# Four cosine-row buffers, copies two blocks ahead of the exponential, last mixes ahead of the low parts

## The diff under test

There are four cosine-row buffers instead of two, at free addresses, and the start credits of `index_done` and `exp_done` grow from 2 to 4 with them. ScalarE copies blocks 0 and 1 first, and then block j + 2 ahead of the exponential of block j. `IN_LOOP` becomes 9: nine blocks of cosines stand ahead of the first plain units, so two fewer units fall into the rounds and two more behind them. In the last part VectorE mixes tile 5 and takes the variances of tile 4 ahead of the first low parts, and the variances of tile 5 come two low parts sooner; ScalarE writes `z_hi` of tile 4 ahead of the first high part, and the x1 column copies come one unit sooner.

```diff
@@ -50,8 +50,9 @@
 BANKS = 8
 TOP = 3
 GATHERS = 10
+COS_ROWS, AHEAD = 4, 2
 PLAIN = 16
-IN_LOOP = 8
+IN_LOOP = 9
 POOL_MIXES = range(12, 20)
 POOL_X1 = (0, 1, 2, 4, 5)
 CREDIT = 1
@@ -144,7 +145,7 @@
         y_rows = at("y_rows", 0, N)
 
         unit_hi, unit_lo = at("unit_hi", 12, N, F32R), at("unit_lo", 24, N, F32R)
-        cos_rows = [at(f"cos_rows{i}", 36 + 12 * i, N) for i in range(2)]
+        cos_rows = [at(f"cos_rows{i}", kb, N) for i, kb in enumerate((36, 48, 113, 125))]
         gather = cols(at("gather", 60, GATHERS * TOP * P)[:, :])
         exp_dump = at("exp_dump", 75, N, BF16)
 
@@ -205,7 +206,7 @@
 
         start_values = {
             lo_kept: RAWS, chunk_used: SPLITS,
-            corr_turned: CREDIT, corr_kept: CREDIT, tanh_done: SLOTS, probs_used: PROBS, index_done: 2, exp_done: 2,
+            corr_turned: CREDIT, corr_kept: CREDIT, tanh_done: SLOTS, probs_used: PROBS, index_done: COS_ROWS, exp_done: COS_ROWS,
             gate_ready: CREDIT, k0_lo: CREDIT, kv_ready: CREDIT, y0_kept: CREDIT, y0_cols: CREDIT, att_kept: CREDIT,
             x1_turned: CREDIT, x1_cols: CREDIT, a_turned: CREDIT, a_cols_kept: CREDIT, a_lo_kept: CREDIT,
             h_staged: CREDIT, h_turned: CREDIT, h_lo_kept: CREDIT, row_out: CREDIT,
@@ -417,7 +418,7 @@
 
 
             def gathers_of(j):
-                pool.wait_ge(index_done, 2 + j + 1)
+                pool.wait_ge(index_done, COS_ROWS + j + 1)
                 if j >= GATHERS and j - GATHERS < POOL_MIXES[0]:
                     pool.wait_ge(mix_last_step, TOP * ((j - GATHERS) // BPT + 1))
                 for k in range(TOP):
@@ -674,18 +675,21 @@
 
                         act.wait_ge(index_done, j + 1)
                         act.wait_ge(exp_done, j + 1)
-                    copy(cos_rows[j % 2][:, n * TW:(n + 1) * TW], bank(cos_bank(u))).then_inc(cos_kept, 1)
+                    copy(cos_rows[j % COS_ROWS][:, n * TW:(n + 1) * TW], bank(cos_bank(u))).then_inc(cos_kept, 1)
 
             def cos_exp(j):
                 act.wait_ge(cos_kept, TILES * (j + 1))
-                act.wait_ge(exp_done, j + 2)
-
-                act.activation(exp_dump[:, :], cos_rows[j % 2][:, :], ACT.Exp,
+                act.wait_ge(exp_done, COS_ROWS + j)
+
+                act.activation(exp_dump[:, :], cos_rows[j % COS_ROWS][:, :], ACT.Exp,
                                accum_out=exp_sum[:, j:j + 1]).then_inc(exp_done, 1)
 
             act.wait_ge(side_done, job_f(1, 0) + 3)
+            for j in range(AHEAD):
+                cos_copies(j)
             for j in range(BLOCKS):
-                cos_copies(j)
+                if j + AHEAD < BLOCKS:
+                    cos_copies(j + AHEAD)
                 if j % BPT == 1 and j > BPT:
                     diff_exp(j // BPT - 1)
                 cos_exp(j)
@@ -694,7 +698,7 @@
             top_exp(TILES - 1)
             diff_exp(TILES - 1)
 
-            act.wait_ge(index_done, 2 + BLOCKS)
+            act.wait_ge(index_done, COS_ROWS + BLOCKS)
 
             def high_unit(s):
                 wait_unit(act, s)
@@ -750,14 +754,13 @@
                 if what == "a" and b == 0 and c == 11:
                     x1_cols_of(tau)
 
+            x1_hi_of(4)
             for s in range(FIRST_SPLIT, UNITS):
                 high_unit(s)
-                if s == FIRST_SPLIT + SPLITS - 1:
-                    x1_hi_of(4)
                 if s == FIRST_SPLIT + 6:
                     x1_hi_of(5)
                 for tau in range(TILES - 1):
-                    if s == x1_turn_unit(tau) + SPLITS:
+                    if s == x1_turn_unit(tau) + SPLITS - 1:
                         x1_cols_of(tau)
                     if s == a_unit(tau) + SPLITS - 3:
                         a_stage_of(0, tau)
@@ -1393,7 +1396,7 @@
             def shares(q):
 
                 nonlocal steps
-                dve.wait_ge(exp_done, 2 + BPT * (q + 1))
+                dve.wait_ge(exp_done, COS_ROWS + BPT * (q + 1))
                 r = exp_sum[:, BPT * q:BPT * (q + 1)]
                 dve.reciprocal(r, r).then_inc(weight_step, 1)
                 dve.wait_ge(weight_step, steps + 1)
@@ -1439,11 +1442,11 @@
 
             def top_of(j):
                 dve.wait_ge(cos_kept, TILES * (j + 1))
-                dve.max(top_v[:, j * 8:(j + 1) * 8], cos_rows[j % 2][:, :]).then_inc(top_done, 1)
+                dve.max(top_v[:, j * 8:(j + 1) * 8], cos_rows[j % COS_ROWS][:, :]).then_inc(top_done, 1)
 
             def index_of(j):
                 dve.wait_ge(top_done, j + 1)
-                dve.max_index(top_i[:, j * 8:(j + 1) * 8], top_v[:, j * 8:(j + 1) * 8], cos_rows[j % 2][:, :]).then_inc(
+                dve.max_index(top_i[:, j * 8:(j + 1) * 8], top_v[:, j * 8:(j + 1) * 8], cos_rows[j % COS_ROWS][:, :]).then_inc(
                     index_done, 1)
 
             mixes = 0
@@ -1503,13 +1506,13 @@
 
             shares(TILES - 1)
             weights(TILES - 1)
+            mix_rows(TILES - 1)
+            x1_variances(4)
             low_unit(FIRST_SPLIT)
             low_unit(FIRST_SPLIT + 1)
-            mix_rows(TILES - 1)
-            x1_variances(4)
+            x1_variances(5)
             low_unit(FIRST_SPLIT + 2)
             low_unit(FIRST_SPLIT + 3)
-            x1_variances(5)
 
 
             def a_cols_of(b, tau):
```

## What the kernel has to compute

```python
# _L0_gnn_ref, behind two tanh-attention blocks that leave x as (3072, 128)
fenzi = x @ x.T
fl = jnp.sqrt(jnp.sum(x * x + 1e-06, axis=1, keepdims=True))
cos_sim = jax.nn.softmax(fenzi / (fl @ fl.T), axis=-1)
top_v, top_i = jax.lax.top_k(cos_sim, TOPK)          # TOPK = 3
cw = jax.nn.softmax(top_v, axis=-1)
neighbor_sess = jnp.sum(cw[..., None] * x[top_i], axis=1)

# the whole
x = _layernorm(x + _L0_gnn_ref(x, adj, ...), axis=-1)   # called x1 below
x = _layernorm(x + _L1_gnn_ref(x, adj, ...), axis=-1)   # two Chebyshev layers, K = 3:
#   Tx1 = L @ x;  Tx2 = 2.0 * (L @ Tx1) - x             # L is adj, 3072 x 3072
```

## Where the time went without the edit

| | |
|---|---|
| time, median of 3 (lowest to highest) | 1306.2 us (1305.41 to 1306.82) |
| profiled execution, its own time | 1304.43 us |
| its span | 1302.7 us |
| mean granted TensorE clock | 0.981 |
| PE busy | 1248.7 us (96%) |
| ACT busy | 820.8 us (63%) |
| DVE busy | 697.7 us (54%) |
| POOL busy | 168.9 us (13%) |

### One profiled run, no edit

One profiled execution on the slowest core, in us unless ns is written; L12 is line 12 of the kernel. 1 busy time (PEld: TensorE's weight loads), 2 busy tenths in 40 slices (PEclk: granted clock), 3 DMA queues, 4 the chain that ended last, 5 costly groups with the idle time before them and its releaser, 6 DMA issues.

```text
span 1302.7 us, 17630 instructions
## 1 busy us (share of the span) xinstructions
PE 1248.7 (96%) x6030; PEld 782.7 (60%) x6030; DVE 697.7 (54%) x801; ACT 820.8 (63%) x945; POOL 168.9 (13%) x194
## 2 busy tenths in 40 slices
PE   9999999999999999999998599997899999999996
PEld 8777744444444444444446355553688778888774
DVE  4787510000000001111118999994589889888996
ACT  4676646555655565655548677771577777777773
POOL 0210000000000000000003444464200000000332
PEclk9999999999999999999998799999899999999998
DMA  7988300000001000000006155559478989999992
GB/s 248 349 289 284 126 1 1 1 1 1 1 1 49 1 1 9 9 9 9 1 9 219 27 147 153 158 156 308 150 259 297 313 312 330 335 330 323 311 321 110
DMA packets 66167, 193.93 MB, mean 149 GB/s; under 512 B 7424, under 2 KB 11264, under 8 KB 65984
## 3 DMA queue, kind: packets, MB, share of 16 engines
q1 hardware_dynamic: 62112, 184.51, 41.2%
q0 software_dynamic: 2704, 6.03, 1.7%
q10 hardware_dynamic: 1296, 2.62, 0.6%
HBM read 189.99 MB, written 3.15 MB: 148 GB/s over the span
## 4 chain that ended last, share of the span: by engine, by line
PE 86%; DVE 7%; issue 2%; DMA 2%; ACT 1%; POOL 1%; POOLq 0%; DVEq 0%; ACTq 0%; SPq 0%
PE ps L942 20%; PE ps L935 17%; PE ps L797 9%; PE ps L795 9%; PE ps L796 9%; PE ps L805 5%; PE ps L1076 2%; DVE top_v L1442 2%; PE ps L1078 2%; DVE top_i L1446 2%; PE ps L1077 2%; PE ps L822 1%; DMA raw_front<-in_adj_t 1%; DVE plane_x L1464 1%; PE ps L951 1%
## 5 line engine op out<-in xcount | busy, mean ns | idle before, releaser
L612 ACT ACTIVATE probs<-ps 128x1024 f32<-128x1024 f32 x288 | 271.5, 1031 | 150.1 <-PE ps L935 150.1
L1187 DVE TENSOR_TENSOR lo_cheb<-raw_cheb,hi_cheb 128x1024 fp32r<-128x1024 f32 x216 | 261.9, 1238 | 54.7 <-ACT hi_cheb L504 50.2
L504 ACT ACTIVATE hi_cheb<-raw_cheb 128x1024 fp32r<-128x1024 f32 x216 | 226.8, 1058 | 95.0 <-PE ps L797 61.5
L942 PE MATMUL ps<-probs,v_rows 128*64 128x512 f32 x1152 | 262.9, 598 | 0.0
L942 PEld LDWEIGHTS ps<-probs,v_rows 128*64 128x64 f32 x1152 | 76.3, 136 | 149.5 <-issue 124.4
L935 PE MATMUL ps<-q_hi,k_hi 64*128 64x512 f32 x576 | 122.9, 421 | 0.0
L795 PE MATMUL ps<-hi_cheb,a_hi 128*128 128x512 f32 x288 | 118.2, 411 | 0.1
L935 PE MATMUL ps<-q_hi,k_lo 64*128 64x512 f32 x576 | 114.4, 390 | 0.0
L935 PE MATMUL ps<-q_lo,k_hi 64*128 64x512 f32 x576 | 113.9, 390 | 0.0
L797 PE MATMUL ps<-hi_cheb,a_lo 128*128 128x512 f32 x288 | 112.6, 391 | 0.0
L796 PE MATMUL ps<-lo_cheb,a_hi 128*128 128x512 f32 x288 | 112.4, 390 | 0.0
(11 more groups left out here) (166 smaller groups left out, 1824.4 us busy)
## 6 DMA issues: line engine op xcount, KB each, us to landing
raw_cheb<-in_adj_t SPq DMA_DIRECT2D x264, 512.0 KB, 5.0
raw_front<-in_adj_t SPq DMA_DIRECT2D x72, 512.0 KB, 5.0
adj_kept<-in_adj_t SPq DMA_DIRECT2D x6, 512.0 KB, 10.9
x_rows_s<-in_x_rows SPq DMA_DIRECT2D x6, 256.0 KB, 4.2
plane_x<-in_x_cols SPq DMA_DIRECT2D x6, 256.0 KB, 5.9
plane_x<-in_x_rows ACTq DMA_DIRECT2D x1, 1536.0 KB, 6.4
y_scratch<-y_rows SPq DMA_DIRECT2D x6, 256.0 KB, 2.3
out_rows<-out_stage POOLq DMA_DIRECT2D x5, 256.0 KB, 4.6
```

The source lines that it names most:

```text
L504: return act.activation(dst, src, ACT.Copy)
L612: act.activation(probs[g % PROBS], ps[:, HEADS * s * TW:HEADS * (s + 1) * TW], ACT.Tanh).then_inc(tanh_done, 1)
L942: mm = pe.matmul(bank(6)[h * DH:(h + 1) * DH, :], v_rows[b][:, g * P + h * DH:g * P + (h + 1) * DH], probs[g % PROBS][:, h * TW:(h + 1) * TW],
L1187: return dve.tensor_tensor(out=dst, in0=a, in1=b.bitcast(F32), op=ALU.subtract)
```

## Measured

Run time went down by 0.73%.

| | before | after |
|---|---|---|
| time, median (lowest to highest) | 1306.51 us (1305.41 to 1308.36) | 1297.3 us (1295.55 to 1298.54) |
| ratio, 95% interval | | 0.9927 (0.9910 to 0.9944) |
| span of the profiled execution | 1302.7 us | 1296.0 us |
| mean granted TensorE clock | 0.981 | 0.986 |

A forecast was written before the change was run, and what follows sets the result against it. Waits for cosine-row buffers and VectorE's late mixes, not the steady TensorE rate, were taken to bound two stretches. Split products 9.6 us earlier, less 1 to 2 us for missing parts, gave 1306.2 - 8 = 1298 us, range 1294 to 1303.

The forecast's parts named there:

- ScalarE's exponentials come later and stall VectorE some 5 us at block 4: First pass: exponentials come two copies later, the first of the top values at about 727, stalling VectorE some 5 us.
- the 8.4 us which TensorE gains: Plain rounds: start near 741.5 (3.7 us) plus one block of cosines less (4.7); some lost waiting for the fourth x1 tile.
- VectorE sets the end of the first pass: End of first pass: VectorE runs late and sets it, with the last index at about 886.
- The sum for the start of the split products: End of first pass: 886 plus 9.8, 9.1 and about 1 puts split products at about 906, 9.6 us earlier.
- the step that counts from the end of GpSimd's mixes: Before split products: adds to the end of GpSimd's mixes the 9.1 us between VectorE's mixes and split products before.
- the charge of 1 us for missing parts: Before split products: about 1 us added because no high and low parts are prepared.
- the missing stock of high and low parts: Behind the start of the split products: missing stock of parts costs 1 to 2 us.
- the copies ahead as one part of a whole that pays: First pass: four buffers let cosine copies pass the 6.33 us gap, and a ninth block is multiplied before the plain rounds.

## Looking back

### Why the prediction was right

The main cause of the 9.5 us is the new order of work behind the last index; the rest of the change gave none of it. Before, VectorE's mixes of the last x1 tile stood behind two low parts of the adjacency. Those needed a load into a buffer that plain products had yet to free (a load waits for the unit six before it, and from 860 to 915 SyncE, which issues the loads, waited 20 times for a plain product, 39.1 us in all). The load landed at 899.5 and the mixes ended at 906.6, though their gathered rows were there by about 892, as the kernel with only the new order shows. TensorE stood idle for 12.63 us. With the new order alone the kernel took 1294.0 us against 1305.66 (ratio 0.9898); with all the rest of the change and the old order it took 1306.03 (0.9999).

The prediction was 1298 us with a range of 1294 to 1303, and 1297.3 was measured. Point by point, with the times after counted on the scale of before (1.7 us less than the trace shows, by the first search for top values):

- That ScalarE's exponentials come later and stall VectorE some 5 us at block 4: right. The wait was 4.79 us, the exponential of the top values came at 726.5 where 727 was forecast, and the plain rounds started at 740.8 where 741.5 was.
- That of the 8.4 us which TensorE gains by the ninth block and the earlier start some are lost waiting for the fourth x1 tile: right in kind. The wait was 7.00 us. That this leaves the buffers without any gain was not said; it shows in the 1306.03 us of the kernel that has all but the new order.
- That VectorE sets the end of the first pass, and not TensorE: right. TensorE was done with the plain products at 905.4 in the trace and waited 4.58 us.
- The sum for the start of the split products (last index 886, 9.8 to the end of GpSimd's mixes, 9.1 on to the split products, 1 for high and low parts not prepared) gave 906, and 908.2 was measured. The last index came at 887.1 and not at 886. And the step that failed is the one that counts from the end of GpSimd's mixes: VectorE's own mixes end last. They waited 6.49 us for the last gather, which landed at 897.6 in the trace, and ended 1.8 us behind GpSimd's (900.7 against 898.8).
- The 9.1 us and the charge of 1 us for missing parts add up to 10.1, and 9.3 were measured. The charge itself was right: the split products started 1.23 us behind the end of `z_lo` of tile 4, where it had been 0.26, because the first low part was not ready. The 9.1 was 0.8 too long: before, GpSimd formed `inv_std` of tile 4 beside low parts and took 1.90 us, and now it took 1.05. Timelines of POOL, before and after:

```profile
908.21 1.90 POOL L395 TENSOR_TENSOR inv_std<-var_eps,half_power 128x4 f32<-128x4 f32 x1 [15.21 <-DVE var_eps L1433]
...
914.10 1.26 POOL L444 TENSOR_TENSOR z_lo<-plane_x,z_hi 128x512 fp32r<-128x512 f32 x1 [0.74 <-ACT z_hi L504]
```

```profile
902.34 1.05 POOL L396 TENSOR_TENSOR inv_std<-var_eps,half_power 128x4 f32<-128x4 f32 x1 [3.51 <-DVE var_eps L1436]
...
907.44 1.27 POOL L445 TENSOR_TENSOR z_lo<-plane_x,z_hi 128x512 fp32r<-128x512 f32 x1 [0.81 <-ACT z_hi L505]
```

- That the missing stock of high and low parts costs 1 to 2 us behind the start: wrong in sign for the whole change. From the start of the split products to the first copy to `a_cols` it took 26.0 us against 27.3 before. TensorE waited for ScalarE once there, 1.43 us, where it had waited four times, 1.79 us together, and 3.4 us of this stretch ran at half the clock instead of 3.8. The column copies that it waits for also come one unit sooner in the change, so what the stock alone costs is not measured.

The last misses, 2.2 us late at the start and about 3 us early behind it, nearly cancel. That the total is closer than its terms is luck.

The forecast also took the copies ahead as one part of a whole that pays. They are a cost. The changed kernel without them (`AHEAD = 0`) took 1286.9 us (ratio 0.9848), 10 us below the change as it was made. There VectorE goes from search to search with next to no wait, where with the copies ahead it lost 11.6 us to the exponentials of the weights, which come in ScalarE's order only after copies that TensorE paces. The change also ends above the new order alone (0.9927 against 0.9898). The two timed intervals just overlap, but by the traces its split products start 3.7 us later, in step with its last index, 3.5 us later.

### What to carry to other kernels

An in-order engine that mixes refills of a pipeline with work on the critical path should do the latter first: a prefetching step whose load waits for another engine's progress blocks everything behind it, however short it is. When buffers are added so that one engine may run ahead, look at what else stands in that engine's queue: the small result that another engine waits for (here 0.2 us of exponentials) must not fall behind the bulk. And time the parts of a bundled change apart, in more than one combination. Here the new order was worth 12 us by itself. The rest gave nothing with the old order. With the new one, copying ahead cost 10 us, and four buffers with a ninth block gave 7 once it was out.

### What the runs showed of the hardware

A GpSimd operation beside VectorE's low parts took longer. Normalising one x1 tile (four instructions) took 3.13 us at 903.50, with VectorE idle, and 5.74 us at 914.46, beside subtractions that VectorE ran back to back. Timelines of POOL and DVE, and the line's durations (ns min/median/max), all of the changed kernel:

```profile
903.50 3.13 POOL L438 TENSOR_SCALAR plane_x<-plane_x,mean_var,inv_std 128x128 f32<-128x128 f32 x4
...
914.46 5.74 POOL L438 TENSOR_SCALAR plane_x<-plane_x,mean_var,inv_std 128x128 f32<-128x128 f32 x4
```

```profile
912.25 4.80 DVE L1190 TENSOR_TENSOR lo_cheb<-raw_cheb,hi_cheb 128x1024 fp32r<-128x1024 f32 x4
```

```profile
L438 POOL TENSOR_SCALAR plane_x<-plane_x,mean_var,inv_std x20: 782/790/1872, 739.2 to 919.4; 128x128 f32<-128x128 f32 x20
```

The subtractions read two tensors of SBUF. By the Trainium skill, page "SBUF — State Buffer", section "Who interferes with whom", a VectorE instruction with two SBUF inputs contends with a GpSimd instruction that reads SBUF, and the ports that the two share are an exclusive lock. The trace agrees: the slowest of the twenty lasts 1.1 us longer than the median, not quite one subtraction of 1.2 us. It held up `z_hi` of tile 5 and, behind it in ScalarE's queue, the column copy for which TensorE waited 1.43 us. The `inv_std` of GpSimd above is a second case: 1.90 us beside low parts, 1.05 with VectorE idle.

The 7.00 us wait for the fourth x1 tile cost TensorE more than its length. These stretches of the changed kernel give the columns: width, busy time of PE, PEld, DVE, ACT and POOL, granted clock, DMA share, GB/s:

```profile
870.00:875.00 5.00, 5.00 (x13) 1.98 (x11) 4.92 (x12) 4.19 (x4) 2.20 (x4) 1.00 0.91 296
875.00:880.00 5.00, 0.20 (x1) 0.00 (x0) 4.96 (x3) 0.00 (x0) 4.48 (x7) 1.00 0.79 265
880.00:882.00 2.00, 0.00 (x0) 0.00 (x0) 2.00 (x5) 0.00 (x0) 1.01 (x3) 0.50 0.05 20
882.00:885.00 3.00, 2.79 (x4) 1.24 (x5) 3.00 (x2) 0.00 (x0) 2.39 (x3) 0.50 0.10 26
885.00:890.00 5.00, 5.00 (x11) 2.23 (x10) 4.58 (x8) 0.43 (x2) 3.29 (x8) 0.82 0.54 146
```

The last matmul ends at 875.2. From 880 on, with TensorE still idle, the granted clock is 0.50 (1.2 GHz), and it is back at 1.00 some 5 us into the new work. The 48 matmuls took 23.15 us, where at the rate of the unbroken run of 64 in the kernel with only the new order (27.63 us) they would take 20.7. The adjacency loads pause as well (20 and 26 GB/s from 880 to 885), since they wait for buffers that TensorE frees. The 2.4 us lost in these matmuls did not reach the time of the changed kernel: TensorE had 4.58 us to spare ahead of the split products.
